# Heavy attention moved into the block of the light attention, with heads in pairs

### What does this kernel compute?

```python
xq = rmsnorm(xq, rms_g)
ctx = rmsnorm(ctx, rms_g)
q = (xq @ w_q)                      # 8 heads of 64
k, v = split(ctx @ w_kv)
v = v * scores_kv
k = concatenate([null_k, k])        # one null row per head
v = concatenate([null_v, v])
attn = softmax(q * 64 ** -0.5 @ k.T)
o = (attn @ v) @ w_out
out.at[batch_idx, iq].set(o * sq)   # then added to the light attention, and a layer norm
```

### What does the change do?

`heavy_block` is gone; its work stands in the block of the light attention. Statistics, powers and scalings of both batches are placed in the last rounds of the light attention's loop. The buffers lie over the light attention's K, V and Q tiles. All transposes and projections of both batches come first, as 26 units over six PSUM banks that ScalarE and VectorE empty in turn; Q is projected for both batches at once, in 512 columns. Then 16 steps of two heads each follow, over all four query tiles without a break. The two heads' scores stand next to each other on the two halves of TensorE's rows, and their mixes alternate between the two halves of its columns. The mix bank of a tile is opened with a zero matmul, and the null rows are added into it by TensorE; VectorE's two operations for that are gone. Inversion, spread, output projection and layer norm of a tile are issued between the next tile's steps.

```diff
+PAIRS = LH // 2
+LAST = BATCH * QT_ * PAIRS
+def heavy_units():
+    order = [("kvT", 0, hh) for hh in range(DH)] + [("qT", 0, hh) for hh in range(DH)] + [("kvT", 1, hh) for hh in range(DH)]
+    order += [("q", 0, m) for m in range(HT)]
+    for b in range(BATCH):
+        order += [("k", b, m) for m in range(HT)] + [("v", b, j) for j in range(KVT)]
+    return order
...
+        old = KT[:, :, :].rearrange("p m t -> p (m t)")
+        halves = lambda a, lo, hi: a[:, lo:hi].rearrange("p (k d) -> p k d", k=2)
+        kvT, qT = (old[:, lo:hi].rearrange("p (h t) -> p h t", h=DH) for lo, hi in ((0, 2048), (2048, 3072)))
+        Q = old[:, 3072:5120].rearrange("p (m t) -> p m t", m=HT)
+        hy, ho = halves(old, 5120, 5632), halves(old, 5632, 6144)
+        invs, mixed = (old[:, lo:lo + HW].rearrange("p (m q) -> p m q", q=P) for lo in (6144, 6656))
+        KK = QTs[:, :, :, :].rearrange("p k m t -> p (k m t)").rearrange("p (m t) -> p m t", m=HT)
+        old = V[:, :, :].rearrange("p c e -> p (c e)")
+        VV = old[:, 0:4096].rearrange("p (j e) -> p j e", e=HW)
+        hprob = old[:, 4096:6144].rearrange("p (k e t) -> p k e t", k=2, e=2)
+        probT = old[:, 6144:8192].rearrange("p (k e n q) -> p k e n q", k=2, e=2, q=P)
+        hxs = K["wqkv"][:, :, :].rearrange("p h e -> p (h e)").rearrange("p (t d) -> p t d", d=D)
+        picked = xs
...
+        banks = [scores_in[0], scores_in[1], ro, turned[0], turned[1], outT]
+        hscore, hturned, mix, extra = banks[2:5], banks[0:2], [outT, bank[0]], bank[1]
...
+            def unit_in(i):
+                kind, b, k = HUNITS[i]
+                to = banks[i % len(banks)]
+                if i == 0:
+                    pe.wait_ge(S["qexped"], 2 * HALVES)
+                if i == 2:
+                    pe.wait_ge(S["rows_full"], PROBLEMS)
+                if i == 3:
+                    pe.wait_ge(S["exped"], 2 * HALVES)
+                if i == 5:
+                    pe.wait_ge(S["mT_full"], HALVES)
+                if i >= len(banks):
+                    emptied(pe, *HUNITS[i - len(banks)])
...
+            def nulls():
+                pe.wait_ge(S["y_done"], TILES)
+                for m in range(HT):
+                    emptied(pe, "q", 0, m)
+                for c in range(BATCH * QT_):
+                    for m in range(HT):
+                        ins = t.matmul(extra[:, c * LH + 2 * m:c * LH + 2 * m + 2], Q[:, m, tokens(c)], H["nkey"][:, m, :], start=True, stop=True)
+                ins.then_inc(S["null_scored"], 1)
+            def hscores(u):
+                c, m = divmod(u, PAIRS)
+                b = c // QT_
+                if u == 0:
+                    for k in range(HT):
+                        emptied(pe, "k", 1, k)
+                    emptied(pe, "v", 1, 0)
+                for e in range(2):
+                    since(pe, "hexped", 2 * u + e - 2)
+                    up = rows_of(e)
+                    t.matmul(hscore[(2 * u + e) % 3][:, :], Q[up, m, tokens(c)], KK[up, m, b * NKV:(b + 1) * NKV], start=True, stop=True,
+                             tile_position=(WIN * e, 0)).then_inc(S["hscored"], 1)
+            def hturns(u):
+                if u == 0:
+                    for k in range(KVT):
+                        emptied(pe, "v", 1, k)
+                for e in range(2):
+                    pe.wait_ge(S["hexped"], 2 * u + e + 1)
+                    since(pe, "probT_full", 2 * u + e - 1)
+                    for kt in range(KVT):
+                        ins = t.transpose(hturned[e][:, kt * P:(kt + 1) * P], hprob[:, u % 2, e, kt * P:(kt + 1) * P], K["ident"][:, :])
+                    ins.then_inc(S["prob_turned"], 1)
+            def hmixes(u):
+                c, m = divmod(u, PAIRS)
+                b = c // QT_
+                if u == 0:
+                    pe.wait_ge(S["expanded"], 1)
+                if m == 0:
+                    since(pe, "mixed_full", c - 1)
+                    t.matmul(mix[c % 2][:, :], zero[:, 0:P], zero[:, :], start=True, stop=False)
+                pe.wait_ge(S["probT_full"], 2 * u + 2)
+                for kt in range(KVT):
+                    for e in range(2):
+                        h = 2 * m + e
+                        ins = t.matmul(mix[c % 2][rows_of(e), m * P:(m + 1) * P], VV[:, b * KVT + kt, h * DHD:(h + 1) * DHD],
+                                       probT[:, u % 2, e, kt, :], start=False, stop=False, tile_position=(0, WIN * e))
+                ins.then_inc(S["mixed_pairs"], 1)
+            def hinverts(c):
+                if c == 0:
+                    pe.wait_ge(S["nsim_full"], 1)
+                since(pe, "hy_full", c)
+                pe.wait_ge(S["null_exped"], c + 1)
+                t.transpose(extra[0:LH, 0:P], nprob[c % 2][:, :], K["ident"][:, :])
+                pe.wait_ge(S["inv_done"], c + 1)
+                t.transpose(extra[0:LH, P:2 * P], inv[c % 2][:, :], K["ident"][:, :]).then_inc(S["inv_turned"], 1)
+            def hspreads(c):
+                pe.wait_ge(S["nprobT_full"], c + 1)
+                pe.wait_ge(S["invT_full"], c + 1)
+                for m in range(HT):
+                    t.matmul(extra[:, m * P:(m + 1) * P], expand[:, m, :], invT[:, :], start=True, stop=True)
+                for m in range(HT):
+                    ins = t.matmul(mix[c % 2][:, m * P:(m + 1) * P], H["nval"][:, m * P:(m + 1) * P], nprobT[:, :], start=False, stop=(m == HT - 1))
+                ins.then_inc(S["spread"], 1)
+            def houts(c):
+                pe.wait_ge(S["mixed_full"], c + 1)
+                for m in range(HT):
+                    ins = t.matmul(extra[:, 0:D], mixed[:, m, :], H["wo"][:, m, :], start=(m == 0), stop=(m == HT - 1))
+                ins.then_inc(S["out_done"], 1)
...
+                if R_ == HALVES:
+                    unit_in(0)
+                    unit_in(1)
                 if 0 <= R_ - 1 < HALVES:
                     mixes(R_ - 1)
+                if R_ == HALVES:
+                    for i in (2, 3, 4):
+                        unit_in(i)
...
+            for i in range(5, len(HUNITS)):
+                if i == HAT["v", 0, 0]:
+                    nulls()
+                unit_in(i)
+            hscores(0)
+            for u in range(LAST):
+                c, m = divmod(u, PAIRS)
+                if u + 1 < LAST:
+                    hscores(u + 1)
+                hturns(u)
+                if u:
+                    hmixes(u - 1)
+                if m == PAIRS - 1:
+                    hinverts(c)
+                if m == 0 and c:
+                    hspreads(c - 1)
+                if m == 1 and c:
+                    houts(c - 1)
+            hmixes(LAST - 1)
+            hspreads(BATCH * QT_ - 1)
+            houts(BATCH * QT_ - 1)
...
+            def hmaxes(u):
+                c, m = divmod(u, PAIRS)
+                if m == 0:
+                    since(dve, "hexped", LH * (c - 1))
+                    since(dve, "null_shift", c - 1)
+                for e in range(2):
+                    h = 2 * m + e
+                    dve.wait_ge(S["hscored"], 2 * u + e + 1)
+                    hs.chain(v.tensor_reduce(hmax[c % 2][:, h:h + 1], hscore[(2 * u + e) % 3][:, :], AXX, ALU.max, negate=True))
+                    tt(out=hmax[c % 2][:, h:h + 1], in0=hmax[c % 2][:, h:h + 1], in1=nsim[:, c, h:h + 1], op=ALU.min).then_inc(S["hmaxed"], 1)
+            def hshift(c):
+                dve.wait_ge(S["hmaxed"], LH * (c + 1))
+                since(dve, "inv_turned", c - 1)
+                tt(out=nprob[c % 2][:, :], in0=hmax[c % 2][:, :], in1=nsim[:, c, :], op=ALU.subtract).then_inc(S["null_shift"], 1)
+            def hinverse(c):
+                dve.wait_ge(S["hexped"], LH * (c + 1))
+                dve.wait_ge(S["null_exped"], c + 1)
+                since(dve, "inv_turned", c - 1)
+                hs.chain(tt(out=hsums[c % 2][:, :], in0=hsums[c % 2][:, :], in1=nprob[c % 2][:, :], op=ALU.add))
+                v.reciprocal(inv[c % 2][:, :], hsums[c % 2][:, :]).then_inc(S["inv_done"], 1)
+            def hcopies(u):
+                for e in range(2):
+                    dve.wait_ge(S["prob_turned"], 2 * u + e + 1)
+                    since(dve, "mixed_pairs", u - 1)
+                    v.tensor_copy(probT[:, u % 2, e, :, :], hturned[e][:, :].rearrange("p (n q) -> p n q", q=P)).then_inc(S["probT_full"], 1)
+            def hmixed(c):
+                dve.wait_ge(S["spread"], c + 1)
+                dve.wait_ge(S["invs_full"], c + 1)
+                since(dve, "out_done", c)
+                tt(out=mixed, in0=mix[c % 2][:, :].rearrange("p (m q) -> p m q", q=P), in1=invs, op=ALU.mult).then_inc(S["mixed_full"], 1)
...
+            hmaxes(0)
+            for u in range(LAST):
+                c, m = divmod(u, PAIRS)
+                if u + 1 < LAST:
+                    hmaxes(u + 1)
+                if m == PAIRS - 2:
+                    hshift(c)
+                if m == PAIRS - 1:
+                    hinverse(c)
```

(211 more changed lines are left out.)

286 lines of the change are left out of this document (30 added, 256 removed).

### Where does the old version spend its time?

One profiled execution on the slowest core, in us unless ns is written; L12 is line 12 of the kernel. 1 busy time (PEld: TensorE's weight loads), 2 busy tenths in 40 slices (PEclk: granted clock), 3 DMA queues, 4 the chain that ended last, 5 costly groups with the idle time before them and its releaser, 6 DMA issues. The chain is left out here.

```text
span 2882.0 us, 43869 instructions
## 1 busy us (share of the span) xinstructions
PE 2533.8 (88%) x14569; PEld 1509.3 (52%) x14569; DVE 1991.4 (69%) x4370; ACT 1498.0 (52%) x3296; POOL 1305.4 (45%) x1249
## 2 busy tenths in 40 slices
PE   4778989898989897889999779889979999998778
PEld 1323435353535353567777546656635665666445
DVE  4999999989999999066767457777644444554334
ACT  6566676767676755233333234544545556545112
POOL 1676858585858586143333224434541222214110
PEclk8889999999999999989999879999779999999788
DMA  5433434333333343020000343233030000001000
GB/s 160 121 131 121 128 114 126 116 122 121 124 119 123 120 123 121 1 70 1 1 1 1 71 67 63 51 68 63 7 97 11 20 16 16 20 16 43 16 4 4
DMA packets 134307, 195.93 MB, mean 68 GB/s; under 512 B 23954, under 2 KB 58899, under 8 KB 134083
## 3 DMA queue, kind: packets, MB, share of 16 engines
q1 hardware_dynamic: 132098, 190.24, 23.4%
q0 software_dynamic: 960, 2.62, 0.3%
q10 hardware_dynamic: 1024, 0.26, 0.1%
HBM read 153.95 MB, written 13.63 MB: 58 GB/s over the span
## 5 line engine op out<-in xcount | busy, mean ns | idle before, releaser
L383 POOL TENSOR_TENSOR ma_seen<-ma_state,ma_cs 128x1024 f32<-128x1024 f32 x256 | 603.2, 2357 | 360.0 <-DVE ma_state L948 353.1
L948 DVE TENSOR_TENSOR_SCAN ma_state<-ma_decay,ma_last,ma_drive 128x512 f32<-128x512 f32 x512 | 650.3, 1270 | 0.0
L571 PE MATMUL ma_acc<-ma_seen,ident 128*128 128x512 f32 x1024 | 489.7, 610 | 41.5 <-POOL ma_seen L383 41.4
L935 DVE TENSOR_TENSOR ma_drive<-ma_weight,ma_bs 128x512 f32<-128x512 f32 x512 | 356.6, 697 | 45.1 <-ACT ma_weight L793 16.8
L571 PEld LDWEIGHTS ma_acc<-ma_seen,ident 128*128 128x128 f32 x1024 | 195.2, 196 | 303.5 <-issue 229.8
L803 ACT ACTIVATE ma_decay<-ma_dt,ma_a_neg 128x512 f32<-128x512 f32 x512 | 338.1, 709 | 2.7 <-POOL ma_dt L421 2.4
L2057 DVE CUSTOM_DVE_ANT_0 sw_score<-sw_score,both_band 128x256 f32<-128x256 f32 (+1 forms) x512 | 197.5, 448 | 94.5 <-PE sw_score L1879 75.0
L2002 ACT ACTIVATE sw_prob<-sw_turned 128x512 f32<-128x512 f32 (+1 forms) x256 | 135.6, 581 | 169.8 <-PE sw_turned L1893 128.8
L104 POOL TENSOR_TENSOR moe_h_low<-both_V,light_wqkv 128x512 fp32r<-128x512 f32 x80 | 104.9, 1311 | 245.9 <-DVE light_wqkv L100 238.4
L1801 POOL TENSOR_SCALAR_AFFINE_SELECT sw_prob<-sw_prob 128x512 f32<-128x512 f32 x128 | 84.3, 659 | 247.6 <-ACT sw_prob L2002 247.6
L544 PE MATMUL ma_bank<-ma_h,ma_w_fc 128*128 128x512 f32 x256 | 124.2, 633 | 20.6 <-ACT ma_h L762 20.6
(11 more groups left out here) (483 smaller groups left out, 5563.4 us busy)
## 6 DMA issues: line engine op xcount, KB each, us to landing
ma_bs<-bc_rows SPq DMA_DIRECT2D x256, 256.0 KB, 3.2
ma_cs<-bc_rows SPq DMA_DIRECT2D x256, 256.0 KB, 3.2
both_wide<-both_kh SPq DMA_DIRECT2D x28, 192.0 KB, 4.3
both_wide<-both_qh SPq DMA_DIRECT2D x20, 256.0 KB, 4.5
x_rows<-X SPq DMA_DIRECT2D x1, 4096.0 KB
light_rows<-li_y SPq DMA_DIRECT2D x32, 128.0 KB, 1.7
out_dram<-li_o SPq DMA_DIRECT2D x32, 128.0 KB, 1.8
X<-in_L_attn_x_dram SPq DMA_DIRECT2D x1, 3584.0 KB, 14.5
```

What stands on the lines that cost most here:

```text
L383: g.tensor_tensor(out=seen[n % RR][:, :, :], in0=state[n % SR][:, :, :], in1=each(cs[n % CR][:, :], 2), op=ALU.mult).then_inc(S["seen_full ...
L571: ins = t.matmul(accs(mm), K["ident"][:, :], seen[n % RR][:, mm, :], start=False, stop=(n % NS == NS - 1))
L935: v.tensor_tensor(out=drive[mm][:, :], in0=weight[mm][:, :], in1=bs[n % CR][:, :], op=ALU.mult).then_inc(S["drive_done"], 1)
L948: v.tensor_tensor_scan(state[n % SR][:, mm, :], decay[s % DR][:, :], drive[mm][:, :], last[:, k, m:m + 1], ALU.mult, ALU.add).then_inc(S[" ...
```

### How fast was the old version?

| what | us |
|---|---|
| median of three runs | 2875.12 (2868.87 to 2882.06) |
| profiled execution, its own time | 2884.03 |
| its span | 2882.0 |
| last TensorE work of the light attention ends | 2667.6 |
| first instruction of the heavy block | 2674.67 |
| busy in the span: TensorE / VectorE / ScalarE / GpSimd | 2533.8 / 1991.4 / 1498.0 / 1305.4 |
| VectorE, per head: maximum of 128x512 (L3292); copy of the turned probabilities (L3312) | 0.688; 0.691 |
| ScalarE, per head: exponential (L3255) | 0.687 and 0.193 to read the sum |
| mean granted TensorE clock of the whole run | 0.924 |

### Faster or slower?

The kernel now needs 2.7% less time.

| | before | after |
|---|---|---|
| median, us | 2878.59 (2868.87 to 2888.68) | 2800.07 (2789.73 to 2816.53) |
| span of the profiled execution | 2882.0 | 2790.0 |
| mean granted TensorE clock | 0.924 | 0.944 |

The ratio is 0.9732, 95% interval 0.9667 to 0.9797: 78.5 us less between the medians. The two profiles lie 92.0 us apart, but 16.4 of that arise ahead of the change: the first score matmul of the light attention starts at 2139.0 before and at 2122.6 after. The sliding attention, whose code is the same, starts its last mix already at 2099.1 before and at 2082.6 after. So stretches are counted here from the start of the light attention's last output projection but one (2662.3 before, 2646.1 after) to the end: 219.7 us before, 143.9 after, 75.8 less.

What follows compares the result with a forecast made beforehand. TensorE, with VectorE about equal, bounds the heads: from 2672, projections 34, null scores 4, opening 4, pairs 59, tile ends 10, last end 15 give 2798; clock 15 makes 2813, 69 less than before. From median 2875: 2806 us, range 2785 to 2832.

Steps and rivals of the forecast that it cites:

- Two heads side by side on the halves of TensorE: In the heavy heads: two share the time, so a pair costs TensorE 3.25 us instead of 5.32.
- VectorE setting the pace at 3.7 us per pair: In the heavy heads: VectorE's 14.90 us for eight heads limits about equally with TensorE; 16 pairs take 59 us.
- of three tile ends all but 10 us were to hide: Between query tiles: three of four ends hide between next heads, leaving about 10 us of TensorE work.
- The forecast for the whole stretch, without its clock term: Heads to end: pipeline opening 4 us, 16 pairs 59, tile-end work about 10, last end 15.
- The clock costing 15 us more: Over the changed span: clock 0.85 even in a good old tile; half-clock stretches add some 15 us, 2798 to 2813.
- Projections starting near 2672 instead of 2685.6: At the end of the light attention: statistics and transposes move into its tail, so projections start near 2672, not 2685.6.
- The second batch's opening off the path: Before the second batch's heads: its opening leaves the path the same way as the first; no separate size given.
- Tile ends between the next heads: At the query tiles' ends: three of four hide between next heads, about 10 us on TensorE not hiding.
- The way to a slower kernel, 2930 us: In the heads: halves don't overlap, clock stays lower, a head costs 5 us; about 2930 us; chance of slower 0.02.

### Why the prediction came out near

Measured was 2800 us, against a forecast of 2806 with 2785 to 2832. From the start of the light attention's last output projection but one to the end, the forecast comes to 150.7 us and 143.9 were measured. The way to the first projection was 5.8 longer than forecast, the projections with the null scores 1.8, the heads and tile ends 0.6, and the 15 us set apart for a lower clock did not come on top. That these errors nearly cancel is luck, and so is a second pair of errors inside the heads and tile ends.

- **Main cause.** Two heads side by side on the halves of TensorE. With the two heads' scores and mixes kept apart and all else as changed, the stretch of heads and tile ends took 131.7 us instead of 88.6, and the median rose from 2800.1 to 2849.0. That is 43 of the 61 us by which this stretch is shorter than in the kernel before (149.8). Some 29 of the 43 are work done in less time at the same clock. The other 14 are the clock, which fell for some 10 us behind each of three tile ends with the heads apart, and for 3.5 us behind one of them with the pairs. One execution of each was profiled, so it is not shown that the pairs keep the clock up. For scores, transposes and mixes of a pair the forecast was 3.25 us, and 3.10 were measured (1.06 + 1.02 + 1.02): eight transposes in a row take less than twice four.
- **VectorE setting the pace at 3.7 us per pair, about equally with TensorE: this step was wrong.** It was read from VectorE's whole busy time in an old tile, with its tile end and the two null operations that were going to leave. A middle tile now takes 18.0 us, with TensorE busy for 17.37 and VectorE for 13.19. The sum held by luck, because a second reading was off the other way: of three tile ends all but 10 us were to hide, and some 16 did not (stretches of 18.0, 18.0 and 17.3 us, less four pairs of 3.1 in each). Mostly their waits hide. Their matmuls, some 4.6 us a tile (inversion 0.3, spread and null mix 2.0, output 2.0, opening the bank 0.3), still stand on the engine that sets the pace. Four pairs of 3.1, these 4.6 and about 1 us of waits make the 18.0. The forecast for the whole stretch, without its clock term, was 88; 88.6 was measured: 16 pairs took 50 instead of 59, and the tile ends, the last end (17.2 instead of 15) and the opening of the pipeline gave that back.
- **The clock costing 15 us more: too large.** The first three tiles ran at a clock of 1.00, the fourth at 0.90, which is 1.7 us, and the projections lost another 1.7. At the last end TensorE's output projection took 3.80 us, much as before (3.63). The term was taken from the old kernel's 0.85 in a good tile. With heads apart and all else as changed, it would have been about right: there the clock fell behind each of the three tile ends that heads follow, which cost 15.5 us.
- **Projections starting near 2672 instead of 2685.6: too early.** Statistics and transposes of the first batch were to be over soon after the light attention's last matmul. The forecast gained 13.6 us there, and 7.8 were measured. The timeline after shows where the rest stayed:

```profile
2646.06 1.99 PE L2685 MATMUL li_bank<-li_wo,li_mT 128*128 128x256 f32 x8
...
2648.09 0.42 DVE L3176 TENSOR_TENSOR li_y<-li_bank,X 128x256 f32<-128x256 f32 x1 [2.47 <-PE li_bank L2685]
2648.43 2.05 DVE L3309 BATCH_NORM_STATS2 li_hstat<-routed_x 128x6 f32<-128x256 f32 x6
...
2653.35 1.94 PE L2734 MATMUL li_score<-ident,light_wqkv 128*128 128x128 f32 x8 [5.29 <-DVE light_wqkv L3322]
```

VectorE takes up the second batch's statistics only behind the residual addition of the last tile but one, for which it waited 2.47 us, and TensorE then waits 5.29 us for the scaled rows of the first batch, which stand behind those statistics in VectorE's order. The light attention's own last projection in turn stands behind these transposes, and starts at 2659.32. With all of this behind the loop, the way to the first projection was 20.4 us, with it inside 15.5, before 23.3.

- **The second batch's opening off the path: right,** 7.9 us. **Tile ends between the next heads: right in kind;** in one piece, with the heads still in pairs, they cost 13.5 us more (6.3 of idle time, 7.2 of busy time, some 4 of it by a lower clock).
- **The way to a slower kernel, 2930 us,** supposed that the halves do not overlap and that the clock stays at its lower level. The halves do overlap. With heads apart in all but the pairs at the tile ends, and these ends in one piece, the median was 2856.3: the mean clock in the heads was 0.78 and not 0.50, and that kernel was still a little ahead of the old one (ratio 0.9934, 0.9900 to 0.9968), with the openings out of the way.

### What carries over to other kernels?

Where TensorE sets the pace and its matmuls use half of its rows or columns, count two neighbours on opposite halves as one, as the pairs here bear out; issue them next to each other, alternating, with nothing between them. Before calling another engine the next limit, strike from its busy time what the change removes and what stands outside the loop. Putting a tile's end between the next tile's heads hides its waits, not its matmuls, when the engine that does them is the limit. A term for the clock belongs to the places where it falls, and not to a mean taken from the kernel that is to go.

### What was not expected of the hardware?

- The granted clock fell to 0.50 while TensorE was busy without a gap. In all seven profiles with the new order it did so at about the same place, for 3.5 us, within 1.3 us of the end of the 32 records of the null scores (two columns each), and cost 1.7 us. In the changed kernel (L2762 null scores, L2751 projection of V, eight of which take 3.43 at 1.00):

```profile
2675.51 3.47 PE li_bank L2762 x32
2678.98 2.43 PE li_ro L2751 x4
2681.41 4.52 PE li_turned L2751 x8
```

- Behind a tile end, 2.0 us of matmuls with 8 of 128 rows, it fell in some cases and not in others. With heads apart it fell behind each of the first three for some 10 us, with TensorE busy for 30.21 of 30.50 us in one such stretch. With only the two heads' mixes moved next to each other, and the same tile ends, it stayed at 1.00 for the 95 us until the last end. With scores and mixes in pairs it fell behind one of the three. What decides was not found out. So a busy TensorE in the profile does not by itself mean the upper level of its clock.
- Mixes on opposite halves of the columns took 1.02 us per pair when alternating, 1.51 when one head's eight records followed the other's eight, and 2.04 with other work between them. Why the second order keeps half of the saving was not found out.
- The same code ahead of the change took 16.4 us more or less between the two profiles; between 2000 and 2100 us, most of it the sliding attention, the granted clock was 0.73 before and 0.95 after. Where executions of one kernel spread by 20 us, a stretch counted from a fixed matmul tells more than the total.
